# Expert tiles with gate and up products one tile ahead of the output, and 128-row tiles in the gated stage

## The edit

It does two things. In both stages the hidden products of tile i+1 are put ahead of the output rows of tile i, and the transposes two tiles ahead; `sg` and `hT` get two buffers each for that, and ScalarE's and VectorE's loops follow the same order. The tile size becomes an argument: the gated stage takes 128 rows (39 tiles) with eight buffers for gathered rows, the plain stage stays at 256 rows (23 tiles, four buffers). The loop of SyncE is not in the diff but for the number of tiles.

```diff
-TILE = 256
-TB = TILE // P
-ROUTED_TILES = K * T // TILE + E - 1
+tiles_of = lambda rows: K * T // rows + E - 1
 CAP = 640
-SLOTS = ROUTED_TILES * TILE
+SLOTS = E * CAP
...
+        self.tile, self.NT = tile, tiles_of(tile)
+        self.NH = NH = E * CAP // P if kind == "softmax2" else self.NT * tile // P
...
-def tiled_experts(nc, sh, name, gate, kind, attn, rows, obuf, wts, bias=None, b_out=None):
+def tiled_experts(nc, sh, name, gate, kind, attn, rows, obuf, wts, tile, bias=None, b_out=None):
+    TILE, TB, N = tile, tile // P, tiles_of(tile)
-    N = ROUTED_TILES
-    NX = 4
+    NX = 8 // TB
-        sg, hT = sb("sg", [P, DC, TILE]), sb("hT", [P, DC, TILE])
+        sg, hT = ([sb(f"{n}{p}", [P, DC, S]) for p in range(2)] for n in ("sg", "hT"))
...
@@ TensorE @@
-                turn_tile(0)
-                for i in range(N):
+                def gate_up(i):
                     p = i % 2
                     pe.wait_ge(xT_ready, i + 1)
                     pe.wait_ge(w_in[p], 16 * (i // 2 + 1))
...
-                    if i + 1 < N:
-                        turn_tile(i + 1)
+
+                def rows_out(i):
+                    p = i % 2
                     pe.wait_ge(h_ready, i + 1)
                     pe.wait_ge(w2_in[p], 16 * W2_DMAS * (i // 2 + 1))
...
+                turn_tile(0)
+                turn_tile(1)
+                gate_up(0)
+                for i in range(N):
+                    if i + 2 < N:
+                        turn_tile(i + 2)
+                    if i + 1 < N:
+                        gate_up(i + 1)
+                    rows_out(i)
@@ ScalarE @@
+                copy_turned(0)
+                copy_turned(1)
+                hidden(0)
+                for i in range(N):
+                    if i + 2 < N:
+                        copy_turned(i + 2)
                     if i + 1 < N:
-                        copy_turned(i + 1)
+                        hidden(i + 1)
                     if i >= 1:
                         store(i - 1)
@@ VectorE @@
+                def product(i):
+                    p = i % 2
+                    v.wait_ge(sg_ready, i + 1)
+                    v.wait_ge(u_ready, i + 1)
+                    if i >= 2:
+                        v.wait_ge(o_ready, i - 1)
+                    elif i == 0:
+                        v.wait_ge(o_s, B)
+                    v.tensor_tensor(hT[p][:, :, 0:TILE], sg[p][:, :, 0:TILE], p_u[p][:, :, 0:TILE], ALU.mult).then_inc(h_ready, 1)
...
                 for i in range(N):
                     p = i % 2
                     if gated:
-                        v.wait_ge(sg_ready, i + 1)
...
-                        if i + 2 < N:
-                            scale(i + 2)
+                        if i + 3 < N:
+                            scale(i + 3)
+                        if i + 1 < N:
+                            product(i + 1)
                     v.wait_ge(o_ready, i + 1)
...
@@ tower @@
-            tiled_experts(nc, sh, "x0", a["L0_ffn_gate_w"], "sigmoid", (wt, "latent", w), rows, obuf, a["L0_ffn_experts"],
+            tiled_experts(nc, sh, "x0", a["L0_ffn_gate_w"], "sigmoid", (wt, "latent", w), rows, obuf, a["L0_ffn_experts"], P,
...
-            tiled_experts(nc, sh, "x1", a["L1_ffn_router_w"], "softmax", (wt, "sparse", w), rows, obuf, a["L1_ffn_experts"],
+            tiled_experts(nc, sh, "x1", a["L1_ffn_router_w"], "softmax", (wt, "sparse", w), rows, obuf, a["L1_ffn_experts"], 2 * P,
```

More of the change, by code:

```diff
@@ L500, in routing_state, with __init__ @@
     sh.weight = sb("weight", [P, KT])
-    sh.tile_expert = sb("tile_expert", [1, ROUTED_TILES], I32)
+    sh.tile_expert = sb("tile_expert", [1, tiles_of(P)], I32)
 class Router:
     LO_CHUNKS = 4
-    def __init__(self, nc, ctx, sh, signals, name, kind, gate, bias, attn, rows, banks, keep):
+    def __init__(self, nc, ctx, sh, signals, name, kind, gate, bias, attn, rows, banks, keep, tile=2 * P):
         sb = lambda n, shape, dt=F32: ctx.enter_context(nc.sbuf_tensor(f"{name}_{n}", shape, dt))
@@ L512, in __init__ @@
         self.sh, self.kind, self.gate, self.bias, self.attn, self.rows, self.keep = sh, kind, gate, bias, attn, rows, keep
-        self.NH = NH = E * CAP // P if kind == "softmax2" else ROUTED_TILES * TB
+        self.tile, self.NT = tile, tiles_of(tile)
+        self.NH = NH = E * CAP // P if kind == "softmax2" else self.NT * tile // P
         self.NV = NV = 5 if kind == "sigmoid" else 2
@@ L530, in __init__ @@
             sb(n, [P, KT]) for n in ("rank", "ebase", "valid", "tf", "hi", "lo"))
-        self.tidx, self.texp = sb("tidx", [1, ROUTED_TILES]), sb("texp", [1, ROUTED_TILES])
-        self.tcmp = sb("tcmp", [1, ROUTED_TILES, E])
+        self.tidx, self.texp = sb("tidx", [1, self.NT]), sb("texp", [1, self.NT])
+        self.tcmp = sb("tcmp", [1, self.NT, E])
         self.row_iota, self.tile_iota = sb("row_iota", [P, P]), sb("tile_iota", [P, NH])
@@ L567, in gpsimd @@
         iota(self.idx8[:], [[1, E]], base=E)
-        iota(self.tidx[:], [[1, ROUTED_TILES]])
+        iota(self.tidx[:], [[1, self.NT]])
         iota(self.base[:], [[CAP, E]])
@@ L775, in vector_place @@
         else:
-            v.tensor_scalar(tiles[:], self.p_tot, TILE / 2 - 0.5, 1.0 / TILE, ALU.add, ALU.mult)
+            v.tensor_scalar(tiles[:], self.p_tot, self.tile / 2 - 0.5, 1.0 / self.tile, ALU.add, ALU.mult)
             v.drain()
@@ L783, in vector_place @@
             v.drain()
-            v.scalar_tensor_tensor(big[:], base[:].unsqueeze(2).broadcast_to([P, E, KT]), float(TILE), self.p_pos,
+            v.scalar_tensor_tensor(big[:], base[:].unsqueeze(2).broadcast_to([P, E, KT]), float(self.tile), self.p_pos,
                                    ALU.mult, ALU.add)
@@ L813, in vector_place @@
             v.tensor_copy(sh.weight[:], self.w2[:].rearrange("p k t -> p (k t)"))
-            v.tensor_tensor(self.tcmp[:], ends[0:1, :].unsqueeze(1).broadcast_to([1, ROUTED_TILES, E]),
-                            self.tidx[:].unsqueeze(2).broadcast_to([1, ROUTED_TILES, E]), ALU.is_le)
+            v.tensor_tensor(self.tcmp[:], ends[0:1, :].unsqueeze(1).broadcast_to([1, self.NT, E]),
+                            self.tidx[:].unsqueeze(2).broadcast_to([1, self.NT, E]), ALU.is_le)
             v.drain()
@@ L820, in vector_place @@
             v.drain()
-            v.tensor_copy(sh.tile_expert[:], self.texp[:]).then_inc(self.experts_ready, 1)
+            v.tensor_copy(sh.tile_expert[:, 0:self.NT], self.texp[:]).then_inc(self.experts_ready, 1)
     def vector_source(self, v):
@@ L863, in router_banks @@
                     bank[7][:, 0:NV * NH].rearrange("p (a n) -> p a n", a=NV))
-        router = Router(nc, ctx, sh, signals, name + "r", kind, gate, bias, attn, rows, router_banks, gated)
+        router = Router(nc, ctx, sh, signals, name + "r", kind, gate, bias, attn, rows, router_banks, gated, tile)
         x_in = [sem(f"x_in{p}") for p in range(NX)]
@@ L939, in shared_out @@
                     for t in range(ST):
-                        last = project_rows(pe, p_o[0][:, t, :], hT, w2[SHARED], t)
+                        last = project_rows(pe, p_o[0][:, t, :], hT[0], w2[SHARED], t)
                     last.then_inc(o_s, 1)
@@ L968, in turn_tile @@
                         pe.wait_ge(xT_ready, i - 1)
-                    turn(pe, p_t[i % 2], xin[i % NX], sh.ident[:]).then_inc(turned, 1)
-                turn_tile(0)
-                for i in range(N):
+                    for c in range(DC):
+                        for t in range(TB):
+                            last = pe.transpose(p_t[i % 2][:, c, t * P:(t + 1) * P], xin[i % NX][:, t, c * P:(c + 1) * P],
+                                                sh.ident[:])
+                    last.then_inc(turned, 1)
+                def gate_up(i):
                     p = i % 2
@@ L980, in _ @@
                     for c in range(DC):
-                        last = project(pe, p_g[p][:, c, :], w1[p], xT[p], c * P)
+                        last = project(pe, p_g[p][:, c, 0:TILE], w1[p], xT[p], c * P)
                     last.then_inc(g_ready, 1)
@@ L984, in _ @@
                         for c in range(DC):
-                            last = project(pe, p_u[p][:, c, :], w3[p], xT[p], c * P)
+                            last = project(pe, p_u[p][:, c, 0:TILE], w3[p], xT[p], c * P)
                         last.then_inc(u_ready, 1)
-                    if i + 1 < N:
-                        turn_tile(i + 1)
+                def rows_out(i):
+                    p = i % 2
                     pe.wait_ge(h_ready, i + 1)
@@ L995, in _ @@
                     for t in range(TB):
-                        last = project_rows(pe, p_o[p][:, t, :], hT, w2[p], t)
+                        last = project_rows(pe, p_o[p][:, t, :], hT[p], w2[p], t)
                     last.then_inc(o_ready, 1)
+                turn_tile(0)
[7 more added lines that the diff above has]
+                    rows_out(i)
             @block.scalar
@@ L1012, in _ @@
```

(42 more changed lines are left out.)

## The program it belongs to

```python
def _L0_ffn_ref(x, gate_w, w1, w2, w3, sw1, sw2, sw3, expert_bias):
    xf = x.reshape(-1, dim)                                   # 2048 rows of 256
    scores = jax.nn.sigmoid(xf @ gate_w.T)
    _, sel = jax.lax.top_k(scores + expert_bias[None, :], 2)  # 2 of 8 experts
    ...
    routed = xf[tok_idx] * scores_sorted[:, None]             # 4096 rows, by expert
    for e in range(8):
        m = (expert_ids == e)[:, None]
        h = jax.nn.silu(routed @ w1[e].T) * (routed @ w3[e].T)
        out_r = out_r + jnp.where(m, h @ w2[e].T, 0)
    shared = jax.nn.silu(xf @ sw1.T) * (xf @ sw3.T) @ sw2.T
    out = shared.at[tok_idx].add(out_r * scores_sorted[:, None])
```

```python
def _moe(x, router_w, w_in, b_in, w_out, b_out):
    probs = jax.nn.softmax(x2 @ router_w, axis=-1)
    top_p, top_e = jax.lax.top_k(probs, 2)
    ...
    for e in range(8):
        m = (se == e)[:, None]
        h = h + jnp.where(m, jax.nn.gelu(xd @ w_in[e] + b_in[e]), 0.0)
    for e in range(8):
        y = y + jnp.where(m, h @ w_out[e] + b_out[e], 0.0)
```

## Baseline

| what | value |
|---|---|
| median of the runs | 2000.37 us |
| the profiled execution, its span | 1998.74 us, 1997.0 us |
| mean granted TensorE clock of the span | 0.924 |
| gated stage, routed tiles (358 to about 505 us) | 23 tiles |
| the stretch 358 to 532 us: TensorE busy, granted clock, DMA share, GB/s | 146.64 us, 0.97, 0.56, 165 |
| plain stage, routed tiles (about 890 to 998 us) | 23 tiles |
| the stretch 880 to 998 us: TensorE busy, granted clock, DMA share, GB/s | 99.78 us, 0.95, 0.79, 228 |
| the four transposes of a tile, TensorE | 0.60 us |
| plain stage, from one tile's bias load issue to the next | 4.65 us |
| first load of a gated tile | 512 KB, 4.1 us median from issue to landing |
| second load of a gated tile | 256 KB |

### Profiler output for the unedited kernel

How to read it: one execution, slowest core, us unless ns; L and a number is a source line. 1 busy time by engine, 2 the same in 40 slices (tenths; PEclk the granted TensorE clock), 3 DMA queues, 4 the chain that set the end, 5 groups by cost and what they waited for, 6 DMA issues and landing times. The chain is left out here.

```text
span 1997.0 us, 28016 instructions
## 1 busy us (share of the span) xinstructions
PE 1593.1 (80%) x9314; PEld 1247.0 (62%) x9316; DVE 1119.0 (56%) x3119; ACT 740.0 (37%) x2060; POOL 390.2 (20%) x508
## 2 busy tenths in 40 slices
PE   2888978999699787748859898499999867888375
PEld 1777847777588455437648687277878655555232
DVE  4777746232476677641136654533333277888686
ACT  0222321111111699512213243134232136899243
POOL 3000012431531000123264000221000081010000
PEclk8999988999899899969969899699999989999688
DMA  4000021566110000138711000423222140000001
GB/s 126 1 0 0 0 89 47 156 208 187 53 32 11 1 2 2 57 91 253 210 56 33 1 1 15 159 74 114 88 73 69 33 133 9 1 2 2 0 0 42
DMA packets 72351, 121.45 MB, mean 61 GB/s; under 512 B 16800, under 2 KB 46624, under 8 KB 70176
## 3 DMA queue, kind: packets, MB, share of 16 engines
q1 hardware_dynamic: 39296, 64.25, 10.6%
q0 software_dynamic: 11712, 32.00, 5.8%
q10 hardware_dynamic: 21216, 23.60, 3.3%
HBM read 94.12 MB, written 25.69 MB: 60 GB/s over the span
## 5 line engine op out<-in xcount | busy, mean ns | idle before, releaser
L2674 PE MATMUL x_bank<-x_xT,x_wf 128*128 128x320 f32 x512 | 140.7, 436 | 1.4 <-ACT x_xT L2696 1.4
L2685 PE MATMUL x_bank<-x_wp,x_hT 128*128 128x256 f32 x640 | 140.3, 380 | 1.1 <-DVE x_hT L2737 1.1
L123 PE MATMUL x_bank<-x_w,x_hT 128*128 128x256 f32 x432 | 109.8, 397 | 30.7 <-ACT x_hT L1041 11.3
L2685 PEld LDWEIGHTS x_bank<-x_wp,x_hT 128*128 128x128 f32 x640 | 121.0, 190 | 19.0 <-DVE x_hT L2737 3.0
L2038 ACT ACTIVATE a_pr<-a_pr,a_negmax 128x256 f32<-128x256 f32 x256 | 127.1, 502 | 8.4 <-POOL a_negmax L1883 5.1
L115 PE MATMUL x_bank<-x_xT,x_w 128*128 128x256 f32 x552 | 128.7, 383 | 1.4 <-ACT x_xT L1022 1.4
L2674 PEld LDWEIGHTS x_bank<-x_xT,x_wf 128*128 128x128 f32 x512 | 98.1, 192 | 42.0 <-ACT x_xT L2696 1.8
L2711 ACT ACTIVATE x_r<-x_bank 128x320 f32<-128x320 f32 x128 | 55.9, 437 | 174.2 <-PE x_bank L2674 174.2
L115 PEld LDWEIGHTS x_bank<-x_xT,x_w 128*128 128x128 f32 x552 | 105.7, 192 | 16.9 <-ACT x_xT L1022 2.0
L2737 DVE TENSOR_TENSOR x_hT<-x_r 128x320 f32<-128x320 f32 x128 | 63.0, 492 | 94.7 <-ACT x_r L2711 94.7
L2450 ACT ACTIVATE a_pr<-a_pr,a_negmax 128x128 f32<-128x128 f32 (+1 forms) x256 | 113.4, 449 | 5.5 <-DVEq L2543 2.3
(11 more groups left out here) (598 smaller groups left out, 3609.9 us busy)
## 6 DMA issues: line engine op xcount, KB each, us to landing
x_w<-L_ffn_experts SPq DMA_DIRECT2D x23, 512.0 KB, 4.1
x_w<-L_ffn_experts SPq DMA_DIRECT2D x46, 256.0 KB, 3.4
slot_results<-x_y ACTq DMA_DIRECT2D x46, 256.0 KB, 4.5
x_wf<-L_ffn_c_fc SPq DMA_DIRECT2D x8, 1024.0 KB, 6.2
x_wp<-L_ffn_c_proj SPq DMA_DIRECT2D x8, 1024.0 KB, 4.8
x_w<-L_ffn_experts SPq DMA_DIRECT2D x23, 257.0 KB, 4.0
slot_results<-x_y ACTq DMA_DIRECT2D x8, 640.0 KB, 6.3
x_bo<-L_ffn_b_out SPq DMA_DIRECT2D x23, 128.0 KB, 3.4
```

The lines of the kernel that those rows point to most:

```text
L123: last = pe.matmul(out, xT[:, c, t * P:(t + 1) * P], w[:, c, :], start=(c == 0), stop=(c == chunks - 1))
L2674: last = pe.matmul(p_g[n % GB], wf[p][:, c, f * P:(f + 1) * P], xT[p][:, c, half * HALF:(half + 1) * HALF], start=(c == 0), stop=(c == DC ...
L2685: last = pe.matmul(p_o[t % 2], hT[:, f, t * P:(t + 1) * P], wp[p][:, f, :], start=(f == 0), stop=(f == FC - 1))
```

## Measured

Slower: a run takes 3.5% more time than it did.

The changed kernel takes 2069.66 us (median of 4, 2064.30 to 2075.96) against 1999.28 us before: a ratio of 1.035, 95% interval 1.0334 to 1.0365. It is 70 us slower. The forecast was 2053 us in a range of 2008 to 2084.

The account below looks back on a forecast made before the run. The prediction took the latency of loads issued by SyncE behind output products to become the loop that sets the pace. It summed 2000 + 45 (gated stage) + 8 (plain stage) = 2053 us, range 2008 to 2084 us.

Parts of the forecast that it names:

- gate(i+1) needs it one period later: Gated stage: tile i+1's first load, not issued before output(i-2) ends, is needed one period later, giving 5.1 us a tile.
- 0.17 + 1.13 + 4.1, less 0.3 us: Gated period from output's end: second issue, next first issue, landing, less transposes beyond one period; 5.1 us, 199 us for 39.
- 4.1 us of landing: Median time a load takes from issue to landing, taken for both stages.
- Landing may shorten a little: Gated loads: a tile moves fewer bytes, so landing could be 0.25 us less, giving 10 us back.
- 145 and 45: Gated stage: 55 us more from the load loop, less 10 us for shorter landing, so plus 45 us.
- plus 8 us forecast: Plain stage: same SyncE loop with a bias load behind y, 5.0 us a tile against 4.65, 8 us for 23 tiles.
- wrong period (5.5 us): Plain stage: 0.89 us to the bias load's issue, 1.1 to next first issue, 4.1 landing, less 0.6; taken as 5.0.
- The rival: Loads land near 2.6 us, gated period 3.6 us, plain about 4.2 us, kernel 1985 us; chance of faster 0.07.
- Hiding its wait gains nothing once loads set the pace: Plain stage: hiding its 0.49 us wait was said to gain nothing once loads set the pace.

## Afterwards

### Why the prediction was right, and where its sum was not

**The cause.** The kernel became 70 us slower because SyncE's issue order was left as it was while TensorE's changed. The second load of tile i waits for the output rows of tile i-2, which now come behind the hidden products of tile i-1, and the first load of tile i+1 stands behind it on the same engine. With the first load issued ahead, and nothing else touched, the kernel took 1984.2 us instead of 2069.7, the gated tiles 136.5 us instead of 212.5 and the plain ones 100.0 instead of 119.0. This mechanism the prediction had named, for both stages, and its range held the result.

**The step that failed: "gate(i+1) needs it one period later".** The prediction set one tile's period equal to the way from an output product's end to the landed load of the next tile but one: 0.17 + 1.13 + 4.1, less 0.3 us, 5.1 us a tile. But on this way lie the hidden products of the tile in between, with their own wait, and its output, and then the wait of the tile that needs the load: two waits and the work of one tile, where a period has one of each. (Where the waits alternate, one of the two is nothing, but then every second period has no wait at all.) The closed loop runs from the hidden products of a tile to those of two tiles on: hidden products, output, the two issues, landing. It is paid once in two tiles. With the prediction's own 4.1 us of landing and the products at full clock (1.95 us, output about 1 us) and 1.3 us for the two issues, that is 8.4 us for two tiles, 4.2 a tile and 163 us a stage, only some 17 us more than the 145.5 of before. With four spare products put ahead of every wait, which kept the clock at 1.00, the loop was seen nearly bare: 175.8 us for the stage, 9.0 us for two tiles on average, 9.48 us in the pair of tiles read from the timeline.

**What was left out: the clock.** The sum took TensorE's work at full speed. In the changed kernel TensorE stood idle for 1.8 to 4.7 us ahead of nearly every second tile (60.5 us in 19 waits), and the granted clock of the stage fell from 1.00 to 0.82: the 16 instructions of the hidden products took up to 3.75 us after such a wait (in one case at a granted clock of 0.50, the 1.2 GHz level) and 1.95 us otherwise (1.00, the 2.4 GHz level). As those products are a link of the loop, the loss lengthens it: with the clock kept up the gated stage was 36.7 us shorter, 175.8 against 212.5. TensorE's busy time says nearly the same. The products of the 39 tiles took 150.8 us in the changed kernel and 119.1 us with the first load issued ahead, 31.7 us less; what makes up the remaining 5 us of the 36.7 is open. Of the 67 us that this stage lost, more than half is therefore the clock and 30 us the loop alone, though the clock would not have fallen without the loop's waits. The Trainium skill, "TensorE: Matmul & The Clock Gate", section "HAM oscillation — how this bites in real kernels", describes a kernel in which every tile computes for less time than it then waits for the next load, and in which each tile therefore starts at half clock. The trace agrees that products behind such a wait can start at half clock; but here the wait comes only in every second tile and is the shorter part, 4.02 us after 7.6 us of work in the two tiles read from the timeline.

**"Landing may shorten a little": it grew.** The median of the 512 KB loads went from 4.1 to 4.9 us. The average traffic was no higher (180 GB/s against 188), but it came in bursts: two second loads and two first loads, 1.5 MB, are issued within about 4 us (454.01 to 457.97), and then nothing for a while. That the bursts lengthen the landing is likely but not shown by itself: with the new order and 256-row tiles the median was 5.1 us at 196 GB/s, with 128-row tiles in the old order 4.6 us at 275 GB/s. The Trainium skill, "DMA: Bandwidth & Descriptors", section "Anatomy of one DMA — SWDGE (gpsimd) path", fits one transfer issued by GpSimd with about 2.0 us plus its bytes at 436 GB/s, which makes an estimate of 3.2 us for 512 KB. These loads are issued by SyncE, and the measurement decides: none of the 39 landed in less than 3.5 us, and their median was 4.9 us.

So the gated stage was forecast at 190 us (145 and 45) and measured at 212.5. The loop as such was forecast 14 us too long (190 against the 175.8 us at full clock, and that although its landings were longer than assumed), and the clock's 37 us were missing. The two errors partly cancel, and the range held for that reason too.

**The plain stage:** plus 8 us forecast, 9.0 measured, from the same wrong period (5.5 us), which the prediction had lowered to 5.0 us because of the smaller loads; measured were 119.0 / 23 = 5.2 us. That the number fits is in part luck. Closed in the same way (1.8 us from the hidden products' start to the output's, output 1.9, 0.89 and 1.1 us to the issues, landing 4.1) the loop is 9.8 us for two tiles, 4.9 a tile (an estimate), so the lowering made up for the wrong period; and the smaller loads landed in 3.9 us (median), against 4.0 before. The waits here are shorter (21.4 us in 16 waits, 3.1 us at most), and the clock stays at 0.96. **The rival** was loads near their 2.6 us minimum, for 1985 us. It did not come: the medians were 4.9 us in the gated stage and 3.9 us in the plain one.

**"Hiding its wait gains nothing once loads set the pace"** held in the changed kernel. Once the loads follow, both stages are shorter than before: 136.5 and 100.0 us with both parts of the change and the first load ahead, against 145.5 and 110.0 before. How much of that the new order of the products gives and how much the new order of the issues is not shown. Of the parts, 128-row tiles in the old order took 1994.8 us (139.1 us for the gated tiles), the new order with 256-row tiles 2005.2 us (138.1 us gated, 117.4 plain). The one gained 0.3%, the other cost 0.3%; together they cost 3.5%, since in the gated stage only short tiles leave TensorE's work (about 3 us a tile) below the loop (4.5 to 5.5 us a tile). In the plain stage TensorE works 4.2 us a tile of 256 rows, and there the loop shows with either tile size of the gated stage.

### What to carry to other kernels

When the order of the consumers is changed, walk through the issue order of the loads again: SyncE issues in program order, so a load stands behind one whose buffer comes free later, and a wait that was harmless before (2.3 us at most in the stretch read) put the whole latency of a load into the compute loop. Write such a loop down closed, from an instruction to its own next turn, and count over how many tiles it runs, instead of measuring one way from release to use. Where a wait on loads enters a TensorE loop of small tiles, reckon with the products behind it at the lower clock as well: here 2.6 to 3.75 us instead of 1.95 behind 18 of 19 waits.

### What the runs showed of the hardware

Work that fills a wait can pay for itself: eight more 128-column instructions a tile ahead of the wait, about 1.06 us each time, made the kernel 32 us faster, by keeping the granted clock at 1.00 instead of 0.82. Halving the columns of a 32-bit product halved its time nearly in full, 16 instructions in 1.95 us with 128 columns against 3.62 us with 256 (a row of before below), with weight loads of the same size between them, so that small tiles were no loss for TensorE: 39 tiles of 128 rows are 4992 rows, 23 of 256 are 5888, and it was busy for 119.1 us of the gated stage with the first load ahead, against 135.1 us before. From one load's issue to the next one on SyncE, with the read of an expert number between them, took about 1.1 us in the rows read (1.09 to 1.13).

```profile
435.44 3.62 PE L115 MATMUL x_bank<-x_xT,x_w 128*128 128x256 f32 x16
```
